# Linear attention and mixture of experts on one core: the last of four state products on GpSimd, VectorE's order of work changed around it

**Trace summary.** How to read it: one execution, slowest core, us unless ns; L and a number is a source line. 1 busy time by engine, 2 the same in 40 slices (tenths; PEclk the granted TensorE clock), 3 DMA queues, 4 the chain that set the end, 5 groups by cost and what they waited for, 6 DMA issues and landing times. The chain is left out here.

```text
span 585.1 us, 13899 instructions
## 1 busy us (share of the span) xinstructions
PE 502.2 (86%) x3430; PEld 407.3 (70%) x3431; DVE 426.6 (73%) x1468; ACT 329.3 (56%) x746; POOL 305.1 (52%) x296
## 2 busy tenths in 40 slices
PE   5799999999999999640499999999999999994792
PEld 2366666666666666530399999999999999994330
DVE  1799999999999999962256666666666666660595
ACT  1566666666666777440155555555555555553287
POOL 0000766666666666657146666666666666664021
PEclk9999999999999999775599999999999999997798
DMA  8400211211111111013222222222222222221896
GB/s 287 142 20 18 56 56 58 58 57 55 55 55 55 55 38 43 32 45 117 64 60 79 73 75 83 70 77 71 82 74 73 77 79 77 72 64 31 301 339 193
DMA packets 41277, 49.93 MB, mean 85 GB/s; under 512 B 7039, under 2 KB 29828, under 8 KB 41248
## 3 DMA queue, kind: packets, MB, share of 16 engines
q1 hardware_dynamic: 32608, 32.60, 18.6%
q0 software_dynamic: 8640, 17.00, 9.1%
HBM read 27.19 MB, written 23.29 MB: 86 GB/s over the span
## 5 line engine op out<-in xcount | busy, mean ns | idle before, releaser
L405 POOL DMA_INDIRECT expert_rows<-yres,slot x128 | 144.1, 1126 | 135.9 <-ACT yres L529 56.0
L420 POOL DMA_INDIRECT expert_out<-yo,fdst x142 | 152.9, 1077 | 103.2 <-ACT yo L574 81.2
L777 PE MATMUL ps<-w2s,kv 128*128 x1136 | 138.0, 275 | 0.0
L777 PEld LDWEIGHTS ps<-w2s,kv 128*128 128x128 f32 x1136 | 132.9, 192 | 0.0
L622 PE MATMUL ps<-xs,wx 128*128 128x512 f32 x256 | 123.5, 607 | 3.1 <-DVE soft L825 1.7
L762 PE MATMUL ps<-xb,state_r 128*128 128x256 f32 x852 | 120.7, 292 | 0.0
L762 PEld LDWEIGHTS ps<-xb,state_r 128*128 128x128 f32 x852 | 107.5, 193 | 0.3 <-DVE xb L1082 0.3
L562 ACT ACTIVATE kv<-ps 128x512 f32<-128x512 f32 x142 | 85.0, 598 | 21.9 <-PE ps L762 6.6
L574 ACT ACTIVATE yo<-ps,fw 128x128 f32<-128x128 f32 x142 | 44.5, 365 | 89.8 <-PE ps L777 89.8
L662 PEld LDWEIGHTS ps<-others_c,state 128*128 128x128 f32 x512 | 60.6, 198 | 27.0 <-DVE state L859 27.0
L849 DVE TENSOR_TENSOR_SCAN state<-dec,kv 128x512 f32<-128x512 f32 x64 | 77.7, 1215 | 0.7 <-ACT dec L466 0.3
(11 more groups left out here) (118 smaller groups left out, 575.5 us busy)
## 6 DMA issues: line engine op xcount, KB each, us to landing
xl<-expert_rows SPq DMA_DIRECT2D x71, 131.0 KB, 2.0
xs<-x SPq DMA_DIRECT2D x16, 256.0 KB, 2.7
state<-expert_out SPq DMA_DIRECT2D x16, 256.0 KB, 4.6
w1s<-expert_out SPq DMA_DIRECT2D x16, 256.0 KB, 5.1
out<-yres SPq DMA_DIRECT2D x16, 256.0 KB, 3.2
expert_out<-yo,fdst POOLq DMA_INDIRECT x142, 2.3
w1s<-w SPq DMA_DIRECT2D x1, 2048.0 KB, 10.4
w2s<-w SPq DMA_DIRECT2D x8, 256.0 KB, 6.0
```

The lines of the kernel that those rows point to most:

```text
L405: pool.indirect_dma_start(out=rows, out_offset=bass.IndirectOffsetOnAxis(ap=slot[:, s % 2, m:m + 1], axis=0), in_=yres[:, s * TL + t, :], ...
L420: pool.indirect_dma_start(out=ybuf, out_offset=bass.IndirectOffsetOnAxis(ap=fdst[:, s.of(RB), t:t + 1], axis=0), in_=yo[:, s.of(RB), t, :] ...
L777: mm = nc.tensor.matmul(ps[:, 5 + s.par, t * P:(t + 1) * P], hb[:, s.par, f, t * P:(t + 1) * P], w2s[:, bass.ds(e, 1), f, :].rearrange("p ...
```

**Timings so far.**

| what | before |
|---|---|
| time, median of 3 runs | 585.04 us (584.5 to 587.25) |
| profiled execution | 586.9 us, of which the profile's span is 585.1 us |
| VectorE busy | 426.6 us (73%) |
| TensorE busy, matmul | 502.2 us (86%) |
| ScalarE busy | 329.3 us (56%) |
| GpSimd busy | 305.1 us (52%) |
| one unit of stage A | 14.46 us (the fourth scans, L849, start at 81.06 and 95.52 us) |

**Reference program.**

```python
def step(state, inp):                      # attention, over the tokens of a sequence
    qq, kk, vv, gg = inp
    state = state * gg[..., None] + kk[..., :, None] * vv[..., None, :]
    out = jnp.einsum('bhd,bhde->bhe', qq, state)
    return (state, out)
...
o = _gla_scan(q, k, v, log_gate)
o = (o - mu) * lax.rsqrt(var + EPS)        # over DV
return gate * o.reshape(B, L, D) @ Wo      # gate = silu(x @ Wg + bg)
...
logits = einsum('td,ed->te', xt, gate_w)   # experts
w_topk, sel = top_k(logits, 2); w_topk = softmax(w_topk)
h = silu(einsum('td,edf->tef', xt, w1)); y = einsum('tef,efd->ted', h, w2)
out = einsum('ted,te->td', y, combine)
...
x = layernorm(x + attention(x)); x = layernorm(x + experts(x))
```

**Change tried.** GpSimd computes the product of group 3 in place, behind a semaphore of its own, `qst3_sb`; it does so for unit s ahead of the scatter of unit s-2. VectorE keeps the products of groups 0 to 2. The product of group 1 comes before the fourth scan, and after that scan come the gate of unit s-1, the small operations of unit s-2, and the product of group 2.

```diff
@@ gpsimd
-            for s in range(UNITS):
-                scatter(s)
+            def last_product(s):
+                pool.wait_ge(q_sb, s + 1)
+                pool.wait_ge(scan_sb, (s + 1) * G)
+                last = state[:, s % 2, G - 1]
+                nc.gpsimd.tensor_tensor(last, qs[:, s % 2], last, ALU.mult).then_inc(qst3_sb, 1)
+
+            for s in range(UNITS + 2):
+                if s < UNITS:
+                    last_product(s)
+                if s >= 2:
+                    scatter(s - 2)
@@ scalar, copy_q
-                    wait(act, qst_sb, (s.n - 1) * G)
+                    wait(act, qst_sb, (s.n - 1) * (G - 1))
+                    wait(act, qst3_sb, s.n - 1)
@@ tensor, heads
-                pe.wait_ge(qst_sb, (s.n + 1) * G)
+                pe.wait_ge(qst_sb, (s.n + 1) * (G - 1))
+                pe.wait_ge(qst3_sb, s.n + 1)
@@ vector, body
                 scan(s, k, 1)
                 product(s, k, 0)
                 scan(s, k, 2)
+                product(s, k, 1)
+                scan(s, k, 3)
+                apply_gate(s - 1, k1)
                 row_diff(s - 2, k2)
                 slot_terms(s - 2, k2)
-                apply_gate(s - 1, k1)
-                scan(s, k, 3)
-                product(s, k, 1)
                 product(s, k, 2)
-                product(s, k, 3)
                 mask_sums(s - 2, k2)
```

More of the change, by code:

```diff
@@ L272, in build @@
             sem(s) for s in ("abs_sb", "sexp_sb", "sln_sb", "lsd_sb", "dec_sb", "gate_sb"))
-        kv_sb, scan_sb, qst_sb = sem("kv_sb"), sem("scan_sb"), sem("qst_sb")
+        kv_sb, scan_sb, qst_sb, qst3_sb = (sem(s) for s in ("kv_sb", "scan_sb", "qst_sb", "qst3_sb"))
         o_ps, osq_sb, hss_sb, hln_sb, hrs_sb, on_sb = (
```

**Predicted.** VectorE was taken to bound stage A at 14.46 us a unit; the 0.6 us saved would be given back, units of 14.9 and 14.35 alternating near 14.6, 0.15 more each, about 2 us in all: 587 us, range 580 to 593.

**Effect.** The edit cost 2.3% of the run time.

| what | before | after |
|---|---|---|
| time, median of 4 runs | 585.03 us (584.5 to 587.25) | 598.79 us (598.11 to 599.13) |
| ratio after to before | | 1.0226 (95% interval 1.0199 to 1.0254) |
| span of the profiled execution | 585.1 us | 596.8 us |
| VectorE busy | 426.6 us | 435.8 us |
| one unit of stage A, gate to gate, most units | 14.45 us | 15.32 us |

What follows compares the result with a forecast made beforehand.

Steps and rivals of the forecast that it cites:

- VectorE's own work falls to about 13.85 us a unit: Stage A: taking one product, about 0.6 us, off VectorE leaves about 13.85 us of its own work a unit.
- GpSimd's product takes 1.2 to 1.3 us: Stage A, group 3: estimated above twice VectorE's 0.6 us and below four times the 0.45 us of 128x128.
- The last scatter runs on past the fourth scan by 0.84 us: GpSimd in stage A: its last scatter ends 0.84 us beyond the scan, so its product begins 0.9 us after it.
- The two engines block each other: After the fourth scan: GpSimd's product and VectorE's product of group 2, with two SBUF operands, hold each other up.
- If VectorE goes first: After the fourth scan: GpSimd ends about 2.7 us after it, `heads` is 1 us late, the unit takes 14.9 us.
- If GpSimd goes first: After the fourth scan, as when scatters ended earlier: VectorE waits 0.5 us and the unit takes 14.35 us.
- `heads` must start within about 1.7 us of the fourth scan's end: TensorE's sum over the products in stage A: the latest start for `heads` in the new order, about 1.7 us.
- the way to the faster side: Stage A: engines do not block, GpSimd ends 2.1 us after the scan, unit 14.2 us, kernel about 581; faster: 0.31.

**Why the prediction was wrong.**

The prediction said: stage A is bound by VectorE, the change takes 0.6 us a unit off it, and the gain is given back because GpSimd's product comes late and collides with VectorE's product of group 2. It gave 587 us with a range of 580 to 593. The kernel took 598.79 us against 585.03, ratio 1.0226 (1.0199 to 1.0254), outside the range. The collision was foreseen; who goes first, and what it costs VectorE, was not.

**The main cause.** While GpSimd computes its product, VectorE's instructions with two SBUF operands wait. In the changed kernel the first such instruction behind the fourth scan is `row_diff`, a multiplication of four elements per partition; it takes 1.61 us instead of 0.14, and all the rest of VectorE's work waits behind it. A unit takes 14.45 - 0.59 + 1.47 = 15.33 us by this sum and 15.32 in the trace. Three runs tie the wait to the product. With `row_diff` moved ahead of the scan, the wait moved to VectorE's next product (2.01 us instead of 0.67), and the kernel stayed at 598.1 us. With GpSimd's product halved to 256 tokens, the waits fell to 0.7 us in all. With the product left out, they were gone. An instruction that reads one operand from PSUM and one from SBUF (`slot_terms`) ran in its usual 0.21 us beside GpSimd's product.

By the section Who interferes with whom of SBUF — State Buffer in the Trainium skill, two SBUF inputs on VectorE contend with a GpSimd instruction that reads SBUF, and an instruction with at most one SBUF input, outside the 2-port perf modes, does not; the traces agree on both (1.61 us for 0.14 with two, 0.21 us unchanged with one).

**The second cause, hidden behind the first.** The change also puts the gate (the multiplication of the normalised heads by `gate`) behind the fourth scan. TensorE computes the output projection, which needs the gate, ahead of `heads`, its sum over the four products; VectorE's `head_sum` needs `heads`; and the next gate comes some way behind `head_sum` on VectorE. With no product on GpSimd at all, the kernel still took 592.4 us and a unit 14.73, of which 7.0 us are the way from the gate to `head_sum`. With the gate put back as well, it took 577.8 us and a unit 13.87, VectorE's work alone. So even without the collision, the changed order would have been slower than before. Either cause alone is enough for a loss: with the gate put back and the whole product on GpSimd, where it is GpSimd that waits for VectorE, the kernel took 594.6 us.

Point by point:

- VectorE's own work falls to about 13.85 us a unit: right, 13.87 with GpSimd's product left out and the gate put back.
- GpSimd's product takes 1.2 to 1.3 us: right, 1.28.
- The last scatter runs on past the fourth scan by 0.84 us, so that the product begins 0.9 us after it: right, 0.86 and 0.89 in a typical unit of the changed kernel.
- The two engines block each other: right, in both directions (`row_diff` 1.61 us for 0.14; GpSimd's product 1.76 us for 1.28 when VectorE's came just ahead of it).
- "So it begins 0.9 us after the scan, when VectorE's product of group 2 [...] is due. If VectorE goes first [...] If GpSimd goes first [...] VectorE waits 0.5 us": this is the step that failed. The 0.5 us holds only if GpSimd's scatters end early. That GpSimd begins 0.9 us after the scan and still goes first had no place in the sum, and it is what happened in every unit from 100 us on. VectorE waits 1.47 us and not 0.5, and in place of units of 14.9 and 14.35 in turn, with a mean of 14.6, nearly all units from there on are of 15.32 us: 0.87 us more than before and not 0.15.
- The prediction has no term for `row_diff`, which adds 0.05 us to VectorE's time before, though it has two SBUF operands as well and is due 0.6 us after the scan. That says which instruction waits, and not how large the loss is: with `row_diff` moved ahead of the scan, VectorE's product of group 2 was on record 0.16 us ahead of GpSimd's and yet waited for it, 1.34 us, and the unit took 15.20 us.
- "If VectorE goes first, [...] the unit takes 14.9": with the gate put back VectorE did go first, and the unit took 14.92. In the changed kernel it happened once, in an early unit in which a scatter was still to come, and that unit took 15.99 us.
- "`heads` must start within about 1.7 us of the fourth scan's end": I bound `heads` by the products alone. The gate's way through TensorE was missing. It did not set the time of the changed kernel, whose unit is longer than that loop, but it rules out the gain that I gave as the way to the faster side: 581 us needed a unit of 14.2, and the loop alone takes 14.73.

What a mend would bring is open in part. In the 594.6 us of the whole product on GpSimd with the gate put back, GpSimd's product ends late, and `head_sum` waits 0.70 to 0.86 us for `heads`. Neither this nor any other run with the whole product on GpSimd was faster than before; other orders were not tried.

**What to carry to other kernels.**

Before work goes to GpSimd, list every VectorE instruction that can be issued while it runs and count its SBUF operands; a tiny one can cost as much as a large one (1.47 us for four elements per partition, 1.34 us for 512), because everything behind it waits too. When an instruction moves on a full engine, follow its result round until it comes back to the same engine, and compare that loop with the period; other engines' order counts in it. A wait of this kind shows in no list of waits: the trace has it as busy time, so compare the mean length of each small instruction before and after.

**What the runs showed of the hardware.**

- GpSimd's multiplication of two float32 tiles took 1.28 us for 128x512 and 0.75 us for 128x256, 2.1 ns a column. VectorE's took 0.59 us a piece for 128x512 where three followed one another. GPSIMD Engine Reference in the Trainium skill, section Elementwise — side-by-side cycle accounting, has about 2.6 cycles per element for a `tensor_tensor`, which at its 1.2 GHz is an estimated 2.2 ns a column and 1.1 us for 512 without a fixed part; the traces agree.
- The blocking goes both ways: VectorE's product on record 0.04 us ahead of GpSimd's stretched that one from 1.28 to 1.76 us.
- GpSimd's indirect DMAs are held up by VectorE's instructions with two SBUF operands. Alone, or beside an instruction with one SBUF operand, nearly all take 0.96 to 1.01 us; those that are issued well inside a scan end, with few exceptions, 0.84 to 0.87 us after its end (the scan from 98.02 to 99.15 us, the DMA from 98.60 to 100.01). A product holds them up as well (1.41 us with `row_diff` and product 2 both ahead of the scan, ending 0.92 us after the product) and so does the subtraction that makes `w1lo` from two SBUF tiles (1.96 us in the kernel before). Once a DMA goes on, it is not held again: in the kernel before, the one that ran from 95.89 to 97.50 us overlapped two products. And they did not hold up VectorE in return: before, `row_diff` took 0.14 us at 94.74 us beside one of them.
- The starts on record do not tell who goes first. In the changed kernel `row_diff` could have started at about 99.82 us, when the gate was done, and GpSimd's product is on record from 100.04 us on only, yet `row_diff` waited for it. In the runs in which VectorE lost from ahead, GpSimd's product came straight behind a scatter, 0.02 us after it; where GpSimd had been idle for 1.7 us and VectorE's product was on record 0.04 us ahead, VectorE went first. With half of the product, `row_diff` was held for 0.26 us, up to the end of that scatter, and product 2 lost the rest; with no product it took 0.16 us beside the same scatter, so the scatter by itself does not hold it. That a product that stands in line behind a scatter claims its access ahead of its record is my reading; no run tests it.
- TensorE's granted clock fell from 1.00 to 0.90 with `row_diff` and the product of group 2 both moved ahead of the fourth scan, where TensorE waited 2 us for the gate in each unit of 17 us; two projections took 1.85 us there and 1.02 with the gate's wait at 1.34 us, where the clock stayed at 1.00.
